# Kept context and keys for the second of two large cross-attentions, and a local attention skewed over its groups

### What is the reference?

```python
# cross-attention (layers 0 and 3), y is the context
xn, yn = _ln(x, lnx_g, lnx_b), _ln(y, lny_g, lny_b)
q = einsum('bsc,hcd->bhsd', xn, wq); k = einsum('btc,hcd->bhtd', yn, wk); v = einsum('btc,hcd->bhtd', yn, wv)
a = softmax(einsum('bhsd,bhtd->bhst', q, k) * D ** (-0.5))
o = einsum('bhst,bhtd->bhsd', a, v)              # then @ li1_w + li1_b and an MLP
# local attention (layer 3), K = 16 taps
x_pad = pad(inputs, (7, 8)); local_proj = (x_pad @ w2)[:, idx]; q = inputs @ w1
score = tanh(local_proj + q[:, :, None, :]) @ v
output = einsum('btk,btkh->bth', softmax(score), x_pad[:, idx])
```

### What does the change do?

The first cross stage writes z (one of its two copies) and the keys of every sequence to two arrays in DRAM. The last one, which finds the arrays there, loads both per sequence in place of the context: it has no context statistics, no normalising, no transposes of z, no copies of keys out of PSUM, and z has one copy. The float16 copy of the keys stays.

```diff
-    JOBS = 6
+    reuse = core.kept is not None
+    JOBS = 3 if reuse else 6
+    DONE = 5
...
-    JOB_PLACES = ({(3, 2): 0, (4, 1): 1, (4, 2): 2, (5, 1): 3, (5, 2): 4}, {(0, 1): 5})
+    JOB_PLACES = ({(3, 2): 0, (4, 1): 1, (4, 2): 2}, {}) if reuse else ({(3, 2): 0, (4, 1): 1, (4, 2): 2, (5, 1): 3, (5, 2): 4}, {(0, 1): 5})
+    COPIES = 1 if reuse else 2
+    if not reuse:
+        core.kept = (nc.dram_tensor(f"{name}_z_in_dram", (NB, 128, CHUNKS * C_CTX), F32, kind="Internal").ap(),
+                     nc.dram_tensor(f"{name}_keys_in_dram", (NB, 128, KEY_SLOTS), F32, kind="Internal").ap())
+    kept_z, kept_keys = core.kept
...
+        z = [st.sb(f"z{b}", [128, CHUNKS, COPIES, C_CTX]) for b in range(2)]
...
+            def load_kept(b, i, after):
+                if after:
+                    sp.wait_ge(av_made.sem, av_made.at(b - 2, N - 1))
+                    sp.wait_ge(ctx_loaded.sem, ctx_loaded.at(b - 1, 31))
+                sp.dma_start(keys[i][:, :], kept_keys[bass.ds(b, 1), :, :].rearrange("a p n -> (a p) n")).then_inc(ctx_loaded.sem, 16)
+                sp.dma_start(z[i][:, :, :, :].rearrange("p n a c -> p (n a c)"), kept_z[bass.ds(b, 1), :, :].rearrange("a p n -> (a p) n")).then_inc(ctx_loaded.sem, 16)
+
+            def keep(b, i, after):
+                if after:
+                    sp.wait_ge(ctx_kept.sem, ctx_kept.at(b - 1, 31))
+                sp.wait_ge(job_copied.sem, job_copied.at(b, JOBS - 1))
+                sp.dma_start(kept_keys[bass.ds(b, 1), :, :].rearrange("a p n -> (a p) n"), keys[i][:, :]).then_inc(ctx_kept.sem, 16)
+                dst = kept_z[bass.ds(b, 1), :, :].rearrange("a p (n c) -> (a p) n c", n=CHUNKS)
+                sp.dma_start(dst, z[i][:, :, 0, :]).then_inc(ctx_kept.sem, 16)
...
+            if reuse:
+                load_kept(0, 0, False)
+                sp.wait_ge(ctx_loaded.sem, ctx_loaded.at(0, 31))
+                load_kept(1, 1, False)
+                w.prefetch(sp)
+            else:
+                sp.wait_ge(tables_ready.sem, tables_ready.at(0))
+                load(0)
+                w.prefetch(sp)
+                sp.wait_ge(z_ready.sem, z_ready.at(0))
+                load(1)
+                keep(0, 0, False)
...
+                    if reuse and more:
+                        load_kept(b + 1, 1 - i, True)
+                if more2 and not reuse:
                     sp.wait_ge(z_ready.sem, z_ready.at(b + 1))
...
                 if more:
+                    if not reuse:
+                        keep(b + 1, 1 - i, True)
...
             def prepare(b, i, after):
                 xnorm.power(pool, b)
+                if not reuse:
+                    normalise_context(b, i, after)
+                for k in range(1, 3):
+                    pool.wait_ge(job_copied.sem, job_copied.at(b, k))
+                    nc.gpsimd.tensor_tensor(q16[i][:, q_cut(k)], q[i][:, q_cut(k)], core.ones[:, 0:1].to_broadcast([128, GROUP]), ALU.mult).then_inc(job_done.sem, 1)
+                if reuse:
+                    pool.wait_ge(ctx_loaded.sem, ctx_loaded.at(b, 31))
+                for k in range(3, 6):
+                    if not reuse:
+                        pool.wait_ge(job_copied.sem, job_copied.at(b, k))
+                    nc.gpsimd.tensor_tensor(keys16[i][:, key_cut(k)], keys[i][:, key_cut(k)], core.ones[:, 0:1].to_broadcast([128, 512]), ALU.mult).then_inc(job_done.sem, 1)
+
+            def normalise_context(b, i, after):
...
                     pe.wait_ge(max_loaded.sem, max_loaded.at(b, 16 * f + 15))
+                    if reuse and f == 0:
+                        pe.wait_ge(ctx_loaded.sem, ctx_loaded.at(b, 31))
                 if after or n >= 2:
```

```diff
-    return [("w1", w["L3_attn_w1"]), ("w2", w["L3_attn_w2"]), ("v_among_zeros", np.pad(w["L3_attn_v"], ((0, 0), (TAPS - 1, TAPS - 1))))]
+    return [("w1", w["L3_attn_w1"]), ("w2", w["L3_attn_w2"]), ("v_among_zeros", np.pad(w["L3_attn_v"], ((0, 0), (127, 127))))]
...
+    RUNS = TAPS // TAP_RUNS
...
-        bank = [st.ps(f"bank{i}", [128, 512]) for i in range(6)]
-        x = Turned(st, "x", bank[0])
-        proj = st.sb("proj_padded", [128, U, PADDED])
-        qT = st.sb("qT", [128, U, T])
-        th = [st.sb(f"tanh{b}", [128, TAP_RUNS, U, T]) for b in range(2)]
+        minus_one = st.sb("minus_one", [T, U])
+        minus_mean, offset = st.sb("minus_mean", [T, U]), st.sb("minus_mean_rstd", [T, U])
+        bank = [st.ps(f"bank{i}", [128, 512]) for i in range(8)]
+        x_ps, proj_ps, q_ps, tap_ps, row_ps, band_ps, out_ps = bank[0], bank[1], bank[2], bank[3:5], bank[5], bank[6], bank[7]
+        rows = [st.sb(f"x_rows{b}", [T, U, C]) for b in range(3)]
+        cols = st.sb("x_cols", [128, TOK])
+        proj = [st.sb(f"proj_padded{b}", [128, U, PADDED]) for b in range(2)]
+        qT = [st.sb(f"qT{b}", [128, U, T]) for b in range(2)]
+        th = [st.sb(f"tanh{b}", [128, TAP_RUNS, U, T]) for b in range(RUNS)]
...
-            with sp.Fori(0, GROUPS) as g:
+            for g in range(GROUPS):
                 sp.wait_ge(band_ready.sem, band_ready.at(g))
+                if g >= 1:
+                    sp.wait_ge(band_loaded.sem, band_loaded.at(g - 1, 15))
                 sp.dma_start(band_diagonal, score[:, :, :]).then_inc(band_stored.sem, 16)
                 sp.wait_ge(band_stored.sem, band_stored.at(g, 15))
...
+                    pool.wait_ge(xn_ready.sem, xn_ready.at(g - 1))
+                pool.wait_ge(norm.var_ready.sem, norm.var_ready.at(g))
+                nc.gpsimd.tensor_tensor(norm.rstd[:, :], norm.var[:, :], norm.half[:, :], ALU.pow)
+                nc.gpsimd.tensor_tensor(minus_mean[:, :], norm.mv[:, :, 0], minus_one[:, :], ALU.mult)
+                pool.drain()
+                nc.gpsimd.tensor_tensor(offset[:, :], minus_mean[:, :], norm.rstd[:, :], ALU.mult).then_inc(norm.rstd_ready.sem, 1)
 
         @block.vector
         def _(dve):
...
+            def tap_sums(g, r):
+                if r == 0:
+                    dve.wait_ge(proj_ready.sem, proj_ready.at(g))
+                if g >= 1:
+                    dve.wait_ge(scored.sem, scored.at(g - 1, r))
+                for i in range(TAP_RUNS):
+                    k = r * TAP_RUNS + i
+                    last = nc.vector.tensor_tensor(th[r][:, i, :, :], proj[g % 2][:, :, k:k + T], qT[g % 2][:, :, :], ALU.add)
+                last.then_inc(sum_ready.sem, 1)
+
+            def shift(g):
...
+            statistics(0)
+            for b in range(2):
+                nc.vector.memset(proj[b][:, :, :], 0.0)
+            nc.vector.memset(band[:, :, :], 0.0).then_inc(zeros_ready.sem, 1)
+            statistics(1)
+            for g in range(GROUPS + 1):
+                more = g < GROUPS
+                if more:
+                    tap_sums(g, 0)
+                if g >= 2:
+                    add_output(g - 2)
+                if more:
+                    tap_sums(g, 1)
+                if g >= 1:
+                    shift(g - 1)
+                if more:
+                    tap_sums(g, 2)
+                if g >= 1:
+                    divide(g - 1)
+                if more:
+                    tap_sums(g, 3)
+                if g + 2 < GROUPS:
+                    statistics(g + 2)
+            add_output(GROUPS - 1)
...
+                pe.wait_ge(tanh_done.sem, tanh_done.at(g, r))
+                for i in range(TAP_RUNS):
+
+                    k = r * TAP_RUNS + i
+                    last = nc.tensor.matmul(tap_ps[g % 2][:, 0:TOK], w("v_among_zeros")[:, 127 - k:255 - k], th[r][:, i, :, :].rearrange("p u t -> p (u t)"),
+                                            start=(k == 0), stop=(k == TAPS - 1))
+                last.then_inc(scored.sem, 1)
...
+            turn_x(0)
+            project(0)
+            for g in range(GROUPS + 1):
+                more, ahead = g < GROUPS, g + 1 < GROUPS
+                if more:
+                    score_taps(g, 0)
+                if g >= 1:
+                    turn_scores(g - 1)
+                if more:
+                    score_taps(g, 1)
+                if ahead:
+                    turn_x(g + 1)
+                if more:
+                    score_taps(g, 2)
+                if ahead:
+                    project(g + 1)
+                if more:
+                    score_taps(g, 3)
+                if g >= 1:
+                    turn_band(g - 1)
+                    attend(g - 1)
...
+            def normalise(g):
+                if g >= 3:
+                    act.wait_ge(out_made.sem, out_made.at(g - 3))
+                act.wait_ge(norm.rstd_ready.sem, norm.rstd_ready.at(g))
+                for u in range(U):
+                    last = nc.scalar.activation(rows[g % 3][:, u, :], member(X, g, u), ACT.Identity, scale=norm.rstd[:, u:u + 1], bias=offset[:, u:u + 1])
+                last.then_inc(xn_ready.sem, 1)
+
...
+            for g in range(GROUPS + 1):
+                more, ahead = g < GROUPS, g + 1 < GROUPS
+                if more:
```

(141 more changed lines are left out.)

60 lines of the change are left out of this document (38 added, 22 removed).

### What did one profiled run look like?

How to read it: one execution, slowest core, us unless ns; L and a number is a source line. 1 busy time by engine, 2 the same in 40 slices (tenths; PEclk the granted TensorE clock), 3 DMA queues, 4 the chain that set the end, 5 groups by cost and what they waited for, 6 DMA issues and landing times. The chain is left out here.

```text
span 4940.2 us, 73186 instructions
## 1 busy us (share of the span) xinstructions
PE 4042.8 (82%) x24668; PEld 2139.5 (43%) x24668; DVE 2780.6 (56%) x6724; ACT 1812.2 (37%) x2762; POOL 1097.8 (22%) x1034
## 2 busy tenths in 40 slices
PE   5777799999986659999967877885568699999984
PEld 2344344444445434444434555443134344444442
DVE  5655666566545546666635444335346566666646
ACT  2254344444432215555533210233144244444433
POOL 5845212212200121111023100000036322222111
PEclk8888799999997759999988886886679699999996
DMA  1000000000000110000000000220000000000000
GB/s 40 1 6 1 23 7 9 6 6 9 3 24 0 12 22 11 11 11 8 8 20 1 3 2 0 45 48 22 5 8 1 21 10 6 6 9 6 6 8 7
DMA packets 112812, 56.30 MB, mean 11 GB/s; under 512 B 102686, under 2 KB 108126, under 8 KB 111582
## 3 DMA queue, kind: packets, MB, share of 16 engines
q1 hardware_dynamic: 112606, 53.59, 4.6%
HBM read 51.06 MB, written 1.98 MB: 11 GB/s over the span
## 5 line engine op out<-in xcount | busy, mean ns | idle before, releaser
L1910 DVE TENSOR_REDUCE L_cross_score_max_parts<-L_cross_scores 128x1 f32<-128x512 f32 (+1 forms) x1344 | 814.6, 652 | 534.2 <-PE L_cross_scores L2056 525.8
L2169 ACT ACTIVATE L_cross_expsT<-L_cross_scoresT 128x800 f32<-128x800 f32 x768 | 608.2, 835 | 723.3 <-PE L_cross_scoresT L2071 723.1
L2071 PE MATMUL L_cross_scoresT<-L_cross_q,L_cross_keys 64*128 64x400 f32 x3072 | 618.8, 512 | 22.2 <-DMA L_cross_q<-L_cross_max_by_tile 22.2
L2080 PE MATMUL L_cross_attended<-L_cross_expsT,L_cross_z 128*64 128x400 f32 x3072 | 603.6, 514 | 0.0
L2426 DVE TENSOR_REDUCE L_cross_score_max_parts<-L_cross_scores 128x1 f32<-128x512 f32 (+1 forms) x672 | 410.4, 652 | 209.6 <-PE L_cross_scores L2528 203.0
L2661 ACT ACTIVATE L_cross_expsT<-L_cross_scoresT 128x800 f32<-128x800 f32 x352 | 275.5, 835 | 281.4 <-PE L_cross_scoresT L2543 281.4
L2056 PE MATMUL L_cross_scores<-L_cross_keys_half,L_cross_q_half 64*128 64x512 f16 (+1 forms) x1344 | 339.8, 379 | 32.3 <-DVE L_cross_score_max_parts L1910 25.1
L2071 PEld LDWEIGHTS L_cross_scoresT<-L_cross_q,L_cross_keys 64*128 64x128 f32 x3072 | 286.0, 190 | 163.6 <-issue 50.2
L2080 PEld LDWEIGHTS L_cross_attended<-L_cross_expsT,L_cross_z 128*64 128x64 f32 x3072 | 186.9, 136 | 226.5 <-issue 186.0
L2056 PEld LDWEIGHTS L_cross_scores<-L_cross_keys_half,L_cross_q_half 64*128 64x128 f16 x1344 | 91.8, 93 | 440.9 <-DVE L_cross_score_max_parts L1910 306.4
L174 POOL TENSOR_TENSOR L_cross_x_norm_rstd<-L_cross_x_norm_var_eps,_cross_x_norm_minus_half 100x1 f32<-100x1 f32 x48 | 26.8, 558 | 904.2 <-DVE L_cross_x_norm_var_eps L147 904.2
(11 more groups left out here) (654 smaller groups left out, 7070.2 us busy)
## 6 DMA issues: line engine op xcount, KB each, us to landing
L_cross_ctx<-ctx_rows SPq DMA_DIRECT2D x48, 352.0 KB
L_cross_ctxT<-ctx_cols SPq DMA_DIRECT2D x32, 361.0 KB, 4.1
weights<-L_self_weights_in SPq DMA_DIRECT2D x2, 1218.0 KB, 6.0
weights<-L_experts_weights_in SPq DMA_DIRECT2D x1, 2306.5 KB, 8.9
weights<-L_cross_weights_in SPq DMA_DIRECT2D x2, 1153.0 KB, 5.2
weights<-L_experts_weights_in SPq DMA_DIRECT2D x1, 2199.0 KB, 8.7
weights<-L_rwkv_weights_in SPq DMA_DIRECT2D x1, 1700.5 KB, 14.1
weights<-L_mlp_weights_in SPq DMA_DIRECT2D x2, 643.5 KB, 3.9
```

Source lines behind the costliest of these rows:

```text
L1910: nc.vector.tensor_reduce(top3[:, at, k:k + 1], s_ps[s][:, 0:width], AX.X, ALU.max).then_inc(s_read.sem, 1)
L2071: last = nc.tensor.matmul(t_ps[n % 2][:, s, 0:GROUP], keys[i][on, c * 128:(c + 1) * 128], q[i][on, f * GROUP:(f + 1) * GROUP], start=True, ...
L2080: last = nc.tensor.matmul(o_ps[64 * s:64 * s + 64, 0:GROUP], z[i][:, c, 0, :], p[n % 4][:, s, :], start=(c == 0), stop=(c == STEPS_UNIT - 1))
L2169: nc.scalar.activation(p[n % 4][:, :, :], t_ps[n % 2][:, :, 0:GROUP], ACT.Exp, scale=scale).then_inc(exp_done.sem, 1)
```

### How long did it take before?

| what | value |
|---|---|
| median of 3 runs | 4929.93 us |
| the profiled execution / its span | 4942.02 us / 4940.2 us |
| TensorE, VectorE, ScalarE, GpSimd busy | 82%, 56%, 37%, 22% of the span |
| HBM read, written | 51.06 MB, 1.98 MB |
| load of the cross stage's weights, 1153.0 KB, issue to landing | 5.2 us |
| local stage: first memset / last addition to X starts | 3449.1 us / 3608.3 us |
| local stage: first tap sum of group 2 / of group 3 | 3539.65 us / 3578.69 us |
| weight loads of taps (128x16) at the low clock, successive starts | 3543.95, 3544.62 us |
| weight loads of an MLP matmul (128x128, 400 columns moved) at the low clock | 3893.16, 3893.82 us |

### What was predicted before the run?

TensorE was taken to bound the cross stages, while the local stage's groups ran one after another with TensorE waiting by turns for ScalarE and VectorE. Sum: 4930 - 39 (cross) - 49 (local) + 1 (stores) = 4843 us, 8 times in 10 between 4805 and 4880.

### Did it help?

The kernel now needs 1.5% less time.

The changed kernel takes 4859.31 us, the median of 4 runs (4855.98 to 4862.42), against 4932.25 us for the kernel before beside it: a ratio of 0.9851, 95% interval 0.9834 to 0.9868, or 73 us less. The forecast was 4843 us in a range of 4805 to 4880 us.

What follows compares the result with a forecast made beforehand.

Steps and rivals of the forecast that it cites:

- The local stage: Four groups of 39.0 us each, skewed to turns of 18 to 24 us plus about 25 us fill and drain: 49 us less.
- Wide tap blocks cost nothing: Local stage: stationary blocks 128 wide instead of 16 cost nothing, since weight loads follow 0.67 us apart either way at low clock.
- Stores in the first cross stage, 1 us: First cross stage: stores share a queue with small transfers of maxima but are issued some 20 us ahead; 1 us charged in all.
- The way to a slower kernel: First cross stage: each store delays maxima or sums by 7 us, 105 us in 15 sequences, ending at 4950 us; slower: 0.04.
- The transposes, 31 us: Last cross stage: dropping twelve context transposes per sequence takes 1.9 us each sequence from TensorE, about 31 us for 16.
- Shorter waits and start, 8 us: Last cross stage: statistics, normalising and key copies leave VectorE, GpSimd and ScalarE, shortening waits and the start, 8 us for both.

### Why the forecast held, and which of its terms was off

**What made the kernel faster** is the local stage: the interleaving of its groups took it from 160.2 to 107.1 us, and with only that stage changed the kernel took 4871.9 us where 4933.4 us stood. The same new stage with its groups in plain order took 159.9 us. The reuse of context and keys in the last cross stage gave 17 to 19 us.

**The local stage.** The forecast said 49 us, from a turn of 18 to 24 us for each of four groups and 25 us to fill and drain. The turns are 19.8, 19.7 and 23.4 us (first tap sums at 3458.7, 3478.5, 3498.2 and 3521.6 us). The gain was 53.1 us between the two traces; the old stage took 157.8 and 160.2 us and the new one 107.1 to 110.0 us in all the kernels traced, so 48 to 53 us. The reasoning held: busy times of the taps, sums and tanh stayed at 53, 32 and 25 us, and the waits between them went. The clock helped by a part that the forecast did not count: its mean over the stage rose from 0.69 to 0.85, the smaller matmuls got shorter (435 to 321 ns for one of the product with the rows), and TensorE's busy time fell by 12 us, from 84.2 to 72.3 us, of which the runs do not show how much lay on the path. It is not a second cause: with the new stage's groups in plain order the clock read 0.68 and TensorE was busy for 84.4 us.

**Wide tap blocks cost nothing.** This held to within one or two microseconds: blocks of 16 columns gave a stage of 110.0 us, blocks of 128 gave 107.1 to 109.4 us.

**Stores in the first cross stage, 1 us.** This held: its turn went from 53.07 to 53.12 us, 0.8 us in 16 sequences, with 1.18 MB more to write in each. The way to a slower kernel, maxima stuck behind stores, did not happen: in the changed kernel the stores of one sequence are issued at 772.0 and 772.6 us and the next maxima at 790.3 us, when the queue is idle again. TensorE's wait for these maxima is 0.62 us where it was 0.56 us.

**The transposes, 31 us: this term was mis-sized.** The forecast took the union of their spans, 24.9 us for 13 sequences, and let all of it come off the path since TensorE was 97% busy. They brought 0.9 us in each of 14 turns, 12.6 us; those of the first two sequences fall into the stage's start, whose whole gain was 4.5 to 6.2 us. Two thirds of them stood in the one gap where TensorE would have had to wait anyway, for maxima that take 2.34 us from their turning, over VectorE and a transfer, to the scores that use them. Busy is not the same as bounding at such a place: 1.11 us of transposes left and 0.38 us was saved. The test is a kernel with the same work in which the two remaining query jobs were moved one place later, so that one of them fills that gap: its turn is 51.35 us instead of 52.17 us, TensorE's wait for the transfer 8.3 us instead of 15.6 us in about 13 sequences, and it takes 4841.8 us. A smaller part of the error is in the price. A set of four transposes moves the next matmul by only 0.53 to 0.59 us, and without the three sets TensorE is busy for 1.55 us less per turn, where the forecast had 1.9 us. A single transpose has a mean of 282 ns, but those of a set overlap. The Trainium skill (TensorE: Matmul & The Clock Gate, Part 4: PE-mode transpose) gives about 275 ns for a 128x128 bf16 transpose in one kernel and says that the access latency makes up most of it; the mean of the float32 transposes here is close to it, and the spacing shows that such a duration is not what removing one saves.

**Shorter waits and start, 8 us.** The start gave 4.5 to 6.2 us. The waits did not get shorter. That for VectorE's maxima is 5.5 us in about 13 sequences after; the profiled execution before has 10.4 us, but with five disturbed turns in it, and with the old cross stages in an execution without such turns it is 5.5 us too. That for the transfer doubled, as said. So the cross stages together brought 17 to 19 us where 39 us were forecast.

The sum of parts, about 51 + 18 - 1 = 68 us, is close to the 73 us measured; the forecast had 49 + 39 - 1 = 87 us. The total fell into the range because the local stage, the larger part, came out as forecast and the range was wide enough for an error of 20 us in the cross stage.

### What carries over to other kernels?

Before pricing work taken from the engine that sets the pace, look at what stands beside it in its timeline: work placed between the start of a round trip and its use is free as long as all the work there takes no longer than the trip, and taking it away only uncovers the wait. After taking work out, move other work into the gap it leaves. Where a stage runs groups one after another and no engine is above about half busy, interleaving groups is worth trying: here it gave back 41 of TensorE's 76 us of idle time, and more buffers and copies moved to another engine brought nothing without it.

### What did the runs show that I had not expected?

The trip of the maxima is a floor that hardly varies. From the issue of the transfer (3 or 4 KB) to the matmul that waits for it, 1.72 us pass (4013.52 to 4015.24), and 1.6 to 1.8 us at every such wait in the cross stages, before and after. The 1.18 MB per sequence that now come in through the same queue do not test it: they are issued at 4044.9 us, some 20 us ahead of the next maxima, and the queue is idle again by 4050 us. The Trainium skill (DMA: Bandwidth & Descriptors, Anatomy of one DMA) puts the fixed part of a transfer issued from GpSimd at about 2 us; this one is issued from SyncE, and the trace is a little below it.

The single stages repeat to some hundredths of a microsecond per turn, while whole kernels spread by 5 to 30 us. Part of the spread is seen in the traces: single turns of 54.4 or 56 us in place of 53.1 us, those of about 56 us with a short drop of the granted clock to half, in the profiled run of before five times in the last cross stage and in that of the changed kernel not at all. What sets them off I did not find.
